# Reordering GpSimd's work within a head's step of a gated delta-rule kernel

**Profile.** How to read it: one execution, slowest core, us unless ns; L and a number is a source line. 1 busy time by engine, 2 the same in 40 slices (tenths; PEclk the granted TensorE clock), 3 DMA queues, 4 the chain that set the end, 5 groups by cost and what they waited for, 6 DMA issues and landing times. The chain is left out here.

```text
span 506.7 us, 22609 instructions; the slowest of 8 cores (502.3 to 506.7 us)
## 1 busy us (share of the span) xinstructions
PE 456.4 (90%) x9298; PEld 351.4 (69%) x9298; DVE 399.2 (79%) x921; ACT 337.3 (67%) x701; POOL 334.0 (66%) x470
## 2 busy tenths in 40 slices
PE   1968689899999999999999999999999999999995
PEld 1556578677777676767676767676767676777773
DVE  5988884898898988898989898989898989743212
ACT  2464575587878787878787878787878786425130
POOL 2057586678787868687878787878787876642101
PEclk9978799899999999999999999999999999999996
DMA  8910000101010101010100101010101000000001
GB/s 242 327 51 7 1 2 1 39 8 40 8 39 8 41 8 39 9 41 11 38 19 32 36 13 39 8 39 10 39 8 41 8 4 10 3 8 1 3 2 43
DMA packets 6437, 16.83 MB, mean 33 GB/s; under 512 B 960, under 2 KB 3136, under 8 KB 5824
## 3 DMA queue, kind: packets, MB, share of 16 engines
q1 hardware_dynamic: 6336, 15.39, 9.9%
HBM read 14.86 MB, written 0.52 MB: 30 GB/s over the span
## 5 line engine op out<-in xcount | busy, mean ns | idle before, releaser
L1461 POOL TENSOR_TENSOR G<-G 128x256 f32<-128x256 f32 (+2 forms) x96 | 74.8, 779 | 65.3 <-PE bank L439 41.3
L1114 DVE SCALAR_TENSOR_TENSOR acc<-bank,smalls,acc 128x510 f32<-128x510 f32 x144 | 106.6, 740 | 7.5 <-ACT acc L804 5.6
L1150 DVE TENSOR_TENSOR KQ<-KQ,G 128x512 f32<-128x512 f32 (+1 forms) x112 | 75.1, 670 | 19.6 <-PE bank L448 9.8
L1469 POOL TENSOR_TENSOR KL<-KL,G 128x256 f32<-128x256 f32 x96 | 63.8, 665 | 8.4 <-PE bank L448 7.7
L439 PE MATMUL bank<-KQ,KL 128*64 128x64 f32 x1280 | 56.0, 230 | 12.2 <-POOL KL L1469 11.1
L872 ACT ACTIVATE M<-bank 128x256 f32<-128x256 f32 x80 | 30.2, 378 | 49.7 <-PE bank L470 43.6
L439 PEld LDWEIGHTS bank<-KQ,KL 128*64 128x64 f32 x1280 | 45.3, 139 | 22.7 <-issue 20.6
L371 PE MATMUL bank<-xh,whi 128*128 128x512 f32 x96 | 48.1, 501 | 2.5 <-POOL wlo L1505 1.6
L1492 POOL TENSOR_TENSOR mb<-cst,b2n 128x128 f32<-128x128 f32 x96 | 42.8, 465 | 10.6 <-DVE b2n L1137 10.6
L804 ACT ACTIVATE acc<-bank,smalls 128x512 f32<-128x512 f32 x48 | 33.0, 687 | 25.1 <-PE bank L373 24.6
L1505 POOL TENSOR_TENSOR wlo<-wraw,whi 128x128 fp32r<-128x128 f32 (+1 forms) x64 | 42.9, 691 | 7.5 <-ACT whi L943 7.5
(11 more groups left out here) (159 smaller groups left out, 1189.1 us busy)
## 6 DMA issues: line engine op xcount, KB each, us to landing
wraw<-wh_dram SPq DMA_DIRECT2D x16, 448.0 KB, 3.3
wo<-wo_dram SPq DMA_DIRECT2D x1, 2048.0 KB, 19.6
slots<-wup_dram SPq DMA_DIRECT2D x1, 1024.0 KB, 9.9
slots<-wgt_dram SPq DMA_DIRECT2D x1, 1024.0 KB, 12.7
slots<-wdn_dram SPq DMA_DIRECT2D x1, 1024.0 KB, 15.0
wgb<-wgb_dram SPq DMA_DIRECT2D x16, 64.0 KB, 1.9
xt<-x_dram SPq DMA_DIRECT2D x1, 512.0 KB, 3.6
out_dram<-xt SPq DMA_DIRECT2D x2, 256.0 KB, 2.2
```

The source lines that it names most:

```text
L1114: STT(a, s, smalls[:, u.h, c0 + 3 - j:c0 + 4 - j], a, ALU.mult, ALU.add).then_inc(S[f"cv{j}_{n}"], 1)
L1150: TT2(o, o, g, ALU.mult).then_inc(S[f"kq{2 * h}"], 1)
L1461: GT(G[2 * h][:, :].unsqueeze(2), g2[:, :, 0, :], g2[:, :, 1, :], ALU.mult)
L1469: GT(o, s, g, ALU.mult).then_inc(S[f"kl{2 * h}"], 1)
```

**Starting point.**

- time, median of 3: 508.08 us (507.4 to 510.11)
- profiled execution, span of the slowest core: 506.7 us
- TensorE (PE) busy: 456.4 us, 90%
- VectorE (DVE) busy: 399.2 us, 79%
- ScalarE (ACT) busy: 337.3 us, 67%
- GpSimd (POOL) busy: 334.0 us, 66%
- span of the other cores: 502.3 to 506.4 us

**Computes.**

```python
x = L0_attn_hidden_states                       # (16, 256, 256)
xn = _layernorm(x)
q = l2norm(silu(conv4(xn @ Wq))) * DK ** -0.5   # 16 heads of 128
k = l2norm(silu(conv4(xn @ Wk)))
v = silu(conv4(xn @ Wv))
g = exp(-softplus(xn @ Wfa @ Wfb + dt_bias) * exp(A_log))
beta = sigmoid(xn @ Wb)
def step(S, inp):                               # over the 256 tokens
    S = S * gt[..., None]
    delta = (vt - einsum('bhk,bhkv->bhv', kt, S)) * bt[..., None]
    S = S + kt[..., None] * delta[:, :, None, :]
    return S, einsum('bhk,bhkv->bhv', qt, S)
o = rmsnorm(o) * norm_w * sigmoid(xn @ Wga @ Wgb)
return x + o @ Wo + ffn(xn)                     # ternary gated feed-forward
```

**Patch.** In `up`, the waits are split: the gate product G of the next level is issued once the KL before it is done, ahead of the wait for the level's matrix products, and at the first level ahead of the wait for the keys and for the head before. In `step`, the gate sum moves from behind level 8 to ahead of it. The root of the key norms moves from between levels 8 and 16 to between levels 32 and 64. The remainders of the gate and key weights move from ahead of level 64 to behind it. No operation is added or left out.

```diff
@@ def up(u, h):
                 if h == 1:
-                    now(gp, u, "g_ready", "silu_k")
-                    before(gp, u, "lv128_mm", "kq4", "kl4")
+                    now(gp, u, "g_ready")
+                    before(gp, u, "kq4", "kl4")
                 else:
-                    now(gp, u, f"lv{h}_mm", f"kl{h}")
+                    now(gp, u, f"kl{h}")
                     if h < 64:
                         before(gp, u, f"kq{4 * h}", f"kl{4 * h}")
                 if h < 64:
                     g2 = halves(G[h][:, :], 1)
                     GT(G[2 * h][:, :].unsqueeze(2), g2[:, :, 0, :], g2[:, :, 1, :], ALU.mult)
+                if h == 1:
+                    now(gp, u, "silu_k")
+                    before(gp, u, "lv128_mm")
+                else:
+                    now(gp, u, f"lv{h}_mm")
+                if h < 64:
                     o = halves(KL[:, :], h)[:, :, 0, :]
                     s = halves(kq[:, 0, :], h)[:, :, 0, :] if h == 1 else o
                     g = g2[:, :, 1, :].to_broadcast([P, TOK // (2 * h), h])
@@ def step(a, b, c, d, e, p):
                 up(a, 4)
                 scaled_masks(a, 2)
                 spare(a.h, 4)
-                up(a, 8)
                 if c and a.h > 0:
                     gate_sum(c)
+                up(a, 8)
                 spare(a.h, 8)
-                norms(a)
                 up(a, 16)
                 spare(a.h, 16)
                 output_weights(a)
                 up(a, 32)
                 spare(a.h, 32)
+                norms(a)
+                up(a, 64)
                 if e:
                     split_gate(e, p)
                     split_keys(p)
                 if c and a.h == 0:
                     gate_sum(c)
-                up(a, 64)
                 spare(a.h, 64)
                 if c:
                     up(c, 1)
```

**After the run.** The edit hardly moved the run time (+0.36%).

The changed kernel takes 509.8 us (median of 15 runs) against 507.42 us for the kernel before in the same comparison (also 15). The ratio is 1.0036, 95% interval 1.002 to 1.0052: slower by about 1.8 us by the ratio (the medians lie 2.4 us apart), where 504.6 us was predicted. One run of 549.6 us, with one half of the cores at a lower clock, is not in the ratio. All differences in this document are small, at most about 1% of the time.

The account below looks back on a forecast made before the run. TensorE was taken to set the pace in a steady step of 24.69 us. A gain of 0.22 us in 15 steps, 3.3 us, plus perhaps 0.3 us from small gate products, led to 504.6 us, between 500 and 508.5.

Parts of the forecast that it names:

- TensorE's wait for KL ahead of the level-32 products: TensorE's one visible stall in a steady step, 0.87 us, 5.7 us in seven steps; little of it would stay.
- split waits: Small gate products, 0.2 to 0.9 us each, no longer between a level's products and its KL: perhaps 0.3 us in all.
- Only 0.22 us of it stays in a step: At line 497 TensorE waits for VectorE's copy into Tm; VectorE can gain only 0.22 us a step.
- The weight remainders have more than a microsecond to spare: On GpSimd, the moved remainders (1.14 us), like the root and last KL, had over a microsecond to spare.
- TensorE runs unbroken to the next step: From line 497 on, TensorE was to run without a break until the next step.
- The named way to a slower time: Remainders delay the next head's first gate product and what follows by 0.3 us a step: about 512 us; slower, chance 0.10.
- All steps were taken to be alike: The sum counted the same gain of 0.22 us in each of 15 steps, 3.3 us.
- The beginning: Start of the kernel, up to the first steps: the forecast sum held no term for it.

**Why the prediction was wrong.**

The main cause: the weight remainders (two GpSimd subtractions, 1.14 us a step), moved behind level 64, run beside a VectorE add (line 1186, Tt from L and a constant) and stretch it from 0.43 to 0.93 us. With the remainders and the first step's gate sum put back and all else changed, the kernel took 505.42 us, ratio 0.9951 to the kernel before, where the whole change gives 1.0036, and 1.0032 with that gate sum alone put back. So the move of the remainders costs some 0.8%, about 4 us. Two scratch subtractions in the same place, added to that faster kernel, bring it back to 1.005; a root of 1.0 us there leaves it at 0.9957. A loss of up to 3 us in the beginning stands beside this cause and is not explained.

A step below is the distance between two of these adds, and the undisturbed step is the length that a fifth of the 104 middle steps on all cores do not exceed.

**TensorE's wait for KL ahead of the level-32 products goes away: right.** It was 5.7 us in seven steps and is gone. In the middle steps those products start about 0.95 us earlier against VectorE's first KQ of the step; 0.89 us was predicted. The prediction put the wait down to the gate sum and the root between levels 8 and 16. With the split waits alone, and both still there, it falls to 0.2 us too: moving them was not needed for it.

**Only 0.22 us of it stays in a step: right in the figure by luck, wrong in the parts.** The undisturbed step went from 24.69 to 24.49 us, 0.20 us. But with the remainders back it is 24.28 us: the change was worth 0.41 us a step, and the collision takes 0.21 us of it. The split waits alone give 24.49 us too, ratio 0.9965; the prediction had put them down at 0.3 us in the whole kernel.

**The weight remainders have more than a microsecond to spare: this is the step that failed.** It asked only who waits for their result. Nobody does; but they use GpSimd at the time when VectorE adds two operands from the on-chip memory. The 0.50 us that the add loses is partly slack. The rest goes on through VectorE's order: transposition, KQ of the next head, one convolution pass, R. The second solve on TensorE then waits for R: 2.1 us in eight steps. Over all cores this wait stands in 102 of 104 steps; it is in no step of the kernel before or of the one with the remainders put back, and in all 104 with the scratch subtractions. The clause that TensorE runs unbroken to the next step, from the 64-wide products of the inverse (line 497) on, fell with it.

The Trainium skill says in "SBUF — State Buffer" (SBUF is the on-chip memory), sections "SBUF: two separate sides" and "Who interferes with whom", that a VectorE instruction with two SBUF inputs contends with a GpSimd instruction that reads SBUF, and that whoever comes first holds the shared ports for its whole length. The subtractions agree, in both directions: with a remainder already running the add went from 0.43 to 0.93 us; where the add started 0.04 us ahead of a scratch subtraction, the add took 0.42 us and the subtraction 0.97 in place of 0.72 us. The root that was added does not agree: its 1.00 us, with its operands in the same memory, began first and ran over the whole add, which took 0.42 us. Here the measurement decides: the length of the GpSimd instruction alone does not set the loss. Small operands are the likely reason; the root is another operation too, so this is not shown.

**The named way to a slower time was the remainders pushing the next head's gate product back: right suspect, wrong way.** It was to come through GpSimd's order. In the changed kernel that product starts about 0.9 us earlier in the step than in the kernel before, as the split puts it ahead of the waits for the keys and for the head before. With the remainders put back it would start another 1.0 us earlier, but the added root of 1.0 us, which delays it as much, costs nothing.

**All steps were taken to be alike: a term was missing.** Steps of 25.0 us or more rose from 8 to 23 of 104. In part they are TensorE's pauses inside groups of equal matmuls, distances of over 0.6 us from one start to the next: at line 488, the level-16 products, they rose from 0.4 to 2.3 us a core over 13 steps. They stand at the same instructions on many cores. One is in the middle of the kernel. First the changed kernel (core 3), then the same group before (core 1):

```profile
251.99 0.42 PE L488 MATMUL bank<-M,Tt 32*32 32x32 f32 x27
253.21 0.25 PE L488 MATMUL bank<-M,Tt 32*32 32x32 f32 x5 [0.80 <-issue]
```

```profile
250.34 0.76 PE L488 MATMUL bank<-M,Tt 32*32 32x32 f32 x32
```

Nothing that the profile shows holds it ("issue"). Ahead of each such pause at line 488 the trace has a transfer of 16 KB of instructions: for this group it started 2.2 us ahead in the kernel before and 1.3 us ahead in the changed one, on all cores, and such transfers took 0.9 to 1.4 us in both. That the transfer makes the pause is inferred from this. In "Runtime: NRT & Kernel Launch", section "Instruction fetch mechanics", the Trainium skill says that an engine fetches its instructions in blocks of 16 KiB while it executes, a cost it calls mostly hidden. The size agrees, and most of the 75 such transfers of a core have no pause behind them; those that have one cost 0.7 to 1.3 us each. The kernel with the split waits alone has 0.3 us of such pauses at line 488, all that have the new order have 1.4 us or more, so they come with the order, of which the place of the remainders is a part. What makes the fetch start later was not tried and stays open.

**The beginning: a term that the prediction put at nothing.** Up to the second of the adds the changed kernel is 3.0 us later (1.3 us at the first one, 1.7 us in the first step), in one profile each, where the cores of one kernel differ by several microseconds. The late gate sum of the first step is not the reason: with it ahead of level 64 the ratio was 1.0032. Part of this loss, 1.4 us or more by the medians, is in every kernel that was tried, the faster ones too, and its cause is open.

The sum, at the last head's add, where the changed kernel is 2.3 us behind: 13 steps at 0.20 us give 2.6 us, the pauses and other irregular steps take 2.3 of them back, and the beginning adds 3.0 us; medians taken one by one, they do not add up exactly. With the remainders put back the 13 steps are 3.5 us shorter (318.2 against 321.7 us): 2.7 us of it are 13 times 0.21 us, the rest goes with fewer pauses.

**What to carry to other kernels.**

Before work of GpSimd is moved to where "it has slack", look at what VectorE runs at that moment: here a large GpSimd operation that was already running lengthened a VectorE instruction with two SBUF inputs, while a root of 128x4 could stand there for free. Compare the durations of equal instructions between two traces before looking at waits: here 0.5 us in one line led to the main cause, while the longest new wait, 6.5 us, explained nothing. To settle such a case, put a dummy of the same shape in the suspected place, and another of the same length with tiny operands. Then look whether the loss sits where it was suspected in every step: with the scratch subtractions it moved to the next VectorE instruction in 44 of 104.

**What the runs showed of the hardware.**

The collision works both ways. GpSimd's first product behind a level's wait starts together with VectorE's KQ at line 1150 and takes about 0.5 us more than by itself: before, G of 128x32 took 0.75 us there against 0.24 us in the changed kernel, where it stands ahead of the wait; in its place KL went from 0.64 to 1.16 us. Taking G out from behind the wait thus saved only its own 0.24 us, since the product that followed took over the loss.

A root is not free of it either. The root of the key norms (128x4, two inputs) takes 1.0 us as a rule, but about 1.5 us each time a KQ of VectorE is already running when it starts: so in 98 of 128 cases in the kernel before, where it stands between levels 8 and 16, and in about 40 in the changed one. Some 0.46 of the 1.46 us read for it in the kernel before were this.
